# Layer-norm scaling on ScalarE, two shared chunks added by VectorE, and four experts gathered ahead

**Profiler page.** One profiled execution on the slowest core, in us unless ns is written; L12 is line 12 of the kernel. 1 busy time (PEld: TensorE's weight loads), 2 busy tenths in 40 slices (PEclk: granted clock), 3 DMA queues, 4 the chain that ended last, 5 costly groups with the idle time before them and its releaser, 6 DMA issues.

```text
span 300.1 us, 11104 instructions
## 1 busy us (share of the span) xinstructions
PE 268.1 (89%) x4585; PEld 224.0 (75%) x4585; DVE 220.9 (74%) x484; ACT 158.0 (53%) x310; POOL 160.2 (53%) x318
## 2 busy tenths in 40 slices
PE   3799998999999999997889997789978998699990
PEld 2467775787777777766668896688868998698890
DVE  4868997999899888989566868977656776465421
ACT  2357777677677777786652264323253443353220
POOL 5355565355545454689371213211885888766643
PEclk9999999999999999999999999999999999999998
DMA  6921333233333331002234011011231333233326
GB/s 181 300 82 40 110 107 106 59 109 108 109 109 107 93 101 47 4 2 74 72 104 121 3 35 35 0 37 38 61 79 36 41 40 46 43 30 27 26 20 70
DMA packets 27890, 21.12 MB, mean 70 GB/s; under 512 B 2544, under 2 KB 24816, under 8 KB 27840
## 3 DMA queue, kind: packets, MB, share of 16 engines
q1 hardware_dynamic: 23072, 17.12, 19.4%
q0 software_dynamic: 4768, 3.28, 8.8%
HBM read 14.23 MB, written 6.16 MB: 68 GB/s over the span
## 4 chain that ended last, share of the span: by engine, by line
PE 62%; DVE 14%; POOL 8%; issue 7%; ACT 3%; DMA 3%; POOLq 0%; DVEq 0%; ACTq 0%
PE turned_probs L670 9%; PE scores L662 7%; PE bank L685 7%; PE turned_probs L814 6%; PE scores L783 5%; PE scores L785 4%; PE scores L784 4%; PE bank L642 4%; PE scores L656 4%; POOL out_rows L611 3%; PE bank L638 3%; POOL shared_room L593 3%; PE bank L639 3%; PE bank L701 2%; DVE gated L1325 2%
## 5 line engine op out<-in xcount | busy, mean ns | idle before, releaser
L988 ACT ACTIVATE silu<-scores 128x512 f32<-128x512 f32 (+1 forms) x60 | 32.3, 540 | 79.3 <-PE scores L785 79.3
L1325 DVE TENSOR_TENSOR gated<-silu,scores 128x512 f32<-128x512 f32 (+1 forms) x60 | 37.0, 616 | 38.8 <-ACT silu L988 37.2
L511 POOL TENSOR_TENSOR k_masked<-qk,slot_mask 128x512 f32<-128x512 f32 x32 | 33.3, 1040 | 51.1 <-issue 35.5
L783 PE MATMUL scores<-unit_parts,w_high 128*128 128x512 f32 (+1 forms) x120 | 48.0, 400 | 6.9 <-DVE unit_parts L1173 3.6
L909 ACT ACTIVATE probs_t<-turned_probs 128x1024 f32<-128x1024 f32 x32 | 32.8, 1024 | 31.4 <-PE turned_probs L670 31.3
L1098 DVE TENSOR_REDUCE row_max<-scores 128x16 f32<-128x1024 f32 x32 | 39.2, 1225 | 12.6 <-PE scores L662 11.5
L814 PEld LDWEIGHTS turned_probs<-w_sb,gated 128*128 128x128 f32 x336 | 43.1, 191 | 3.7 <-DVE gated L1325 1.6
L814 PE MATMUL turned_probs<-w_sb,gated 128*128 128x128 f32 x336 | 44.1, 275 | 1.0 <-DVE gated L1325 1.0
L785 PE MATMUL scores<-unit_parts,w_low 128*128 128x512 f32 (+1 forms) x120 | 43.6, 363 | 0.0
L784 PE MATMUL scores<-unit_parts,w_high 128*128 128x512 f32 (+1 forms) x120 | 43.5, 363 | 0.0
L611 POOL DMA_INDIRECT out_rows<-ye,to_row x21 | 33.1, 1576 | 13.8 <-DMA out_rows<-ye,to_row 6.0
(11 more groups left out here) (190 smaller groups left out, 460.9 us busy)
## 6 DMA issues: line engine op xcount, KB each, us to landing
w_sb<-in_w SPq DMA_DIRECT2D x21, 256.0 KB, 2.9
xc_t<-in_turned SPq DMA_DIRECT2D x32, 128.0 KB, 2.2
out_rows<-x_sb SPq DMA_DIRECT2D x8, 256.0 KB, 2.3
normed<-t_low SPq DMA_DIRECT2D x4, 256.0 KB, 2.7
normed<-shared_room SPq DMA_DIRECT2D x4, 256.0 KB, 2.6
x_sb<-in_x SPq DMA_DIRECT2D x2, 256.0 KB, 3.8
x_sb<-in_x SPq DMA_DIRECT2D x1, 512.0 KB, 5.5
shared_room<-normed,from_row POOLq DMA_INDIRECT x21, 2.6
```

Of the source, the lines that this page charges most:

```text
L783: pe.matmul(into, w_high[:, m % 2, k, columns], high, start=True, stop=False)
L1325: dve.tensor_tensor(gated[:, n % 2, f, 0:width], silu[:, f % 2, 0:width], bank[2 * (f % 2) + 1][:, 0:width], ALU.mult).then_inc(gated_read ...
```

**Old kernel.**

- time, median of 3 runs: 301.7 us (300.74 to 303.57)
- profiled execution: its own time, its span: 301.82 us, 300.1 us
- TensorE busy: 268.1 us (89%)
- VectorE busy: 220.9 us (74%)
- ScalarE busy: 158.0 us (53%)
- GpSimd busy: 160.2 us (53%)
- share of the chain that ended last: TensorE 62%, VectorE 14%, GpSimd 8%, issue 7%, ScalarE 3%, DMA 3%

**Computes.**

```python
# x: 64 x 64 x 128 = 4096 tokens of 128; 16 heads of 8; 7 routed experts, top 2, CAPACITY 366; 1 shared expert
x = x + xattn(layernorm(x), ctx, ctx, mask, Wq, Wk, Wv, Wo)
y = layernorm(x)
h = layernorm(y) * ln_g + ln_b                      # per channel weight and offset
top_vals, top_idx = top_k(h @ Wr, 2); gates = softmax(top_vals)
# each choice gets a place in its expert, and is dropped past CAPACITY
xe = zeros(7, 366, 128).at[idx, pos].set(h[tok], mode='drop')
ye = (silu(xe @ W1) * (xe @ W3)) @ W2               # d_ff 512
routed = zeros.at[tok].add(ye[idx, pos] * gate)
shared = silu(h @ W1s) * (h @ W3s) @ W2s
return x + routed + shared
```

**Patch.** ScalarE instead of VectorE multiplies by the layer norm's weight and adds the offset for chunks 2 to 7, one activation of 128x512 each, between the silu slots of unit 0; ScalarE's normalisation of chunk 4 comes ahead of the second silu instead of behind it. Shared chunks 4 and 5 are no longer copied by ScalarE and added by GpSimd: VectorE adds them from the PSUM bank to `x_sb` in one instruction each (`join_shared`). GpSimd issues the gathers of four experts, not three, before its loop, without the two adds in between.

```diff
-        AHEAD = 3
+        AHEAD = 4
...
             for c in range(FIRST_ADDED):
-                sp.wait_ge(summed, c + 1)
+                if c < EARLY - 2:
+                    sp.wait_ge(summed, c + 1)
+                else:
+                    sp.wait_ge(joined, c - EARLY + 3)
                 sp.dma_start(out_tiles[:, c * CH:(c + 1) * CH, :], x_sb[:, c * CH:(c + 1) * CH, :]).then_inc(out_stored, 16)
...
             for e in range(AHEAD):
                 gather(e)
-                if e < 2:
-                    add_shared(EARLY - 2 + e)
...
-                        pe.wait_ge(emptied, EARLY if k == (EARLY - 1) % 2 else EARLY - 1)
+                        pe.wait_ge(joined, 2 if k == (EARLY - 1) % 2 else 1)
...
+            def scale_chunk(c):
+                act.wait_ge(t_transposed, c + 1)
+                act.wait_ge(h_ready, c)
+                act.activation(h_t[:, c * CH * P:(c + 1) * CH * P], hidden_bank(c)[:, :], ACT.Identity,
+                               scale=g_col[:, 0:1], bias=b_col[:, 0:1]).then_inc(h_ready, 1)
+
+            act.wait_ge(small_loaded, 16 * 3)
             for f in range(FB):
                 silu_slot(0, f)
+                for c in CHUNKS_OF_SLOT[f]:
+                    scale_chunk(c)
+                if f == 0:
+                    normalise_chunk(4)
                 if f == 1:
-                    normalise_chunk(4)
                     split_unit(1)
                 if f == 2:
                     normalise_chunk(6)
...
                 if n + 1 == EARLY:
-                    empty_bank(EARLY - 2)
                     split_unit(EARLY)
-                    empty_bank(EARLY - 1)
...
+            def join_shared(c):
+                dve.wait_ge(down_done, down_count(c + 1))
+                rows = x_sb[:, c * CH:(c + 1) * CH, :]
+                given = bank[4 + c % 2][:, :].rearrange("p (k d) -> p k d", k=CH)
+                dve.tensor_tensor(rows, rows, given, ALU.add).then_inc(joined, 1)
...
             for slot in range(HIDDEN_SLOTS):
                 for c in CHUNKS_OF_SLOT[slot]:
                     keep_logits(c - 2)
-                    scale_chunk(c)
...
             gate_slot(5, 3)
+            join_shared(EARLY - 2)
             lower_weights(1)
             scale_slots(0)
             lower_unit(EARLY)
...
+            join_shared(EARLY - 1)
```

More of the change, by code:

```diff
@@ L257, in xattn_moe @@
         emptied = sem("emptied")
+        joined = sem("joined")
         last_copied = sem("last_copied")
@@ L617, in _ @@
             for c in range(FIRST_ADDED, NC - 1):
-                pool.wait_ge(emptied, c + 1)
+                pool.wait_ge(emptied, c - 1)
                 add_rows(c * CH, (c + 1) * CH)
@@ L802, in await_down_bank @@
                     else:
-                        pe.wait_ge(emptied, EARLY + n - LATE - 1)
+                        pe.wait_ge(emptied, EARLY - 2 + n - LATE - 1)
             def down(n, k):
@@ L888, in _ @@
                     if k == CH - 1 and not last:
-                        pe.wait_ge(emptied, NC - 1)
+                        pe.wait_ge(emptied, NC - 3)
                     for f in (FB - 1,) if last else range(FB - 1):
```

**Effect.** Change in run time: -1.2%.

| | before | changed |
|---|---|---|
| time, median of 20 runs each, us | 302.81 (300.1 to 304.44) | 299.44 (297.24 to 301.91) |
| profiled execution: its own time, its span, us | 301.82, 300.1 | 297.96, 296.2 |
| TensorE busy, us | 268.1 | 268.4 |
| VectorE busy, us | 220.9 | 216.2 |
| ScalarE busy, us | 158.0 | 161.2 |

The ratio is 0.9883, with a 95% interval of 0.9858 to 0.9908: 3.5 us less, 2.8 to 4.3 us. Two slow runs of the changed kernel (301.75 and 301.91 us) are in its median and not in the ratio. In a later session the same two kernels gave 0.9895 (0.9858 to 0.9932), 3.2 us less. The range given held the time; the likeliest case was 299.1 us.

The account below looks back on a forecast made before the run. The prediction took TensorE, 89% busy, to set the pace, so its waits count. From 301.7 us it took 3.2 us for gathered-row waits and added 0.6 us for the layer-norm part: 299.1 us, range 297.5 to 301.4 us.

Parts of the forecast that it names:

- The range given: Whole kernel: the predicted time would lie between 297.5 and 301.4 us.
- the scaling's term: Layer-norm part: with the scaling on ScalarE, the first product of unit 1 comes about 0.6 us later, +0.6 us.

**Why the prediction was right.**

- **Main cause.** The change is faster because TensorE no longer waits for gathered rows: before, it stood still 3.2 us in two waits (2.3 us the longest) in the experts' stretch; after it, not at all. The kernel with everything of the change but the fourth expert gathered ahead took 302.74 us against 301.98 of the kernel before (ratio 1.0034, 0.9996 to 1.0072), with 3.1 us of these waits. I had said that gathering four experts ahead brings the last gather to near 249 us and ends both waits, -3.2 us. It was issued at 248.23 us instead of 258.56, and the experts' stretch and what follows got 3.28 us shorter.
- **The adds off GpSimd.** I had said that GpSimd gets free near 229 us, before the first scatter's data, because the two adds leave it. It was free at 228.63 us. That this is needed is shown by the fourth expert gathered ahead alone, the adds left on GpSimd: 300.06 against 301.98 us, by the ratio 1.4 us (0.3 to 2.5) of about 3. There the first scatter came 14.21 us after the first expert's first product, against 10.94 us in the changed kernel, the scatters' rounds ran late, VectorE waited 1.94 us to reuse a buffer of expert outputs, and TensorE 1.96 us behind it. The gain is that of two parts together, not a sum of each one's own.
- **The scatter chain.** I had said that it takes 7.2 us a round, ends about 2 us earlier too and does not bind the end. A round took 7.2 to 7.7 us (three issues of 1.55 us with 0.3 us between, some longer, and 2.0 us for the landing), the last one ended 2.2 us earlier on the clock and 1.4 us earlier counted from the first expert's first product. It did not bind the end, but the slack shrank: at the closing stores GpSimd was 0.42 us ahead of the data (0.80 us in a second profile), where before it waited 1.11 us. An estimate from these margins: a further cut on TensorE in this stretch is free of the scatters only up to 0.4 to 0.8 us.
- **The joins on VectorE.** I had put them at 0.7 us each, in idle time: they took 0.68 us, and VectorE still waited 1.57 us for the next transposes after the first. VectorE even lost less time there than before: the two subtractions that make the low part of the first expert's weights took 2.36 us while GpSimd added a chunk, and 1.29 us in the changed kernel, where GpSimd issued gathers instead. The Trainium skill (SBUF — State Buffer, "Who interferes with whom") says that a VectorE instruction with two SBUF inputs contends with a GpSimd instruction that reads SBUF. The trace agrees: the slow subtractions have two SBUF inputs, and so does the 1024-wide comparison that took 1.78 us beside another such add and 0.69 us without.
- **The scaling on ScalarE.** I had said that the second silu waits for two scalings and a normalisation, that its late gate delays the fourth group of TensorE's up products by 0.8 us, that chunk 5's scaling then queues behind a normalisation and a silu, and that unit 1 starts 0.6 us late. Each of these delays was there: the second silu starts 3.6 us after the first, the fourth group comes 11.11 us after unit 0's first product instead of 10.21, TensorE waits 0.46 us for chunk 5's scaling, and unit 1 starts 0.44 us late (0.32 us in a second profile). With the scaling moved alone that stage took 16.46 us instead of 16.01. What I had not seen is that TensorE already waited 0.73 us for a normalisation behind the fourth group. That wait took up nearly all of the 0.90 us, and 0.11 us of it was left. An activation with a weight and an offset per partition also took 0.78 us and not 0.6 us, so a price too low stood beside a cost too high. The Trainium skill (ScalarE: Activation LUTs, "What ACT_TABLE_LOAD costs") gives 186 ns and 0.833 ns an element for an activation with immediate scale and bias, and about 93 ns more for each operand that is a column. Estimated from that page, 512 elements are 0.61 us with none and 0.80 us with two; the trace agrees, with 0.59 us for silu and 0.78 us for the scaling.
- **VectorE's freed time.** I had said that it buys nothing, and the times show no gain from it: it shortened TensorE's wait before the third group of up products from 0.54 to 0.23 us, inside a stage that grew all the same. VectorE was 4.7 us less busy over the kernel, yet with the scaling put back on it the kernel took 298.48 us, beside 298.69 us of the changed kernel in the same session.
- **The size.** I had forecast 2.6 us less, with a chance of 0.55 for a change within 1% and 0.38 for more than 1%; measured were 3.5 us (2.8 to 4.3), 1.2%, and in a second session 3.2 us. The time forecast, 299.1 us, came within 0.4 us of the 299.44 measured, partly by luck: the kernel before was 301.7 us in the 3 runs that I started from and 302.81 us in 20, and this 1.1 us more offset a gain that was 0.9 us larger than forecast. The stages of the two profiles give 3.05 us: the scaling's term was mis-sized by 0.16 us, and 0.08 us came on top in the experts' stretch. The stage between unit 1 and the experts was 0.2 us shorter, but with the same code it varied from 61.16 to 61.34 us. The rest, up to the 3.5 us, is within the interval.

**What to carry to other kernels.**

When one engine issues both the loads that a bottleneck engine waits for and the stores behind it, count its queue from end to end: here, issuing loads earlier paid in full only when something else left that queue; otherwise the stores came late and the wait returned by way of the buffers they must free, and about 3 us became 1.4 us. And an engine at half load is no free place for work: ScalarE was 53% busy, and the scaling moved there cost 0.4 us, because other things that TensorE needs next queue behind it. A delay is to be followed to the next wait of the bottleneck engine, which may take it up: 0.90 us shrank to 0.11 us in a wait of 0.73 us that was there already.

**What the runs showed that I had not expected.**

- A wait of TensorE can be followed by a fall of its granted clock. With everything of the change but the fourth expert gathered ahead, after 2.2 us for gathered rows it stood at 0.50 for about 3 us, which cost 1.7 us of TensorE's time; the same was seen after a wait of 1.6 us in the profile with the scaling moved alone. From the first expert to the closing stores these two profiles took 1.5 and 0.95 us longer than the kernel before. The fall does not follow every such wait: the profile before has waits of 1.6 and 2.3 us, with a granted clock of 1.00 in every 10 us stretch there. Whether fewer falls of the clock are part of the change's gain stays open: side by side, 2 of 7 runs of the changed kernel and 5 of 12 of the kernel before had a mean clock of 0.991 or less.
- Identical code ahead of the change reached unit 0's first product between 140.2 and 142.3 us in eight profiles. A comparison of absolute times would have read the layer norm's stage as 0.6 us faster, where by its length it is 0.4 us slower.
- The slack behind the scatters is small. A gather takes GpSimd 0.95 us and a scatter 1.55 us of issuing at the median, 0.3 us lie between two that wait for nothing, and a round that waits only for the one before starts 2.0 us after that one's last issue ends. I had reckoned with these prices. But with four experts gathered ahead and the adds left on GpSimd the first scatter came 3.3 us later than in the changed kernel, and that was enough to hold up VectorE by 1.94 us and TensorE by 1.96 us in the middle of the experts, where I had looked for the loss at the end of the kernel.
